# Recurrent block of a transformer kernel: GpSimd held back during one mixing step, receptance mixed before values, the next batch's norm moved, another order in batch 0

**Trace summary.** The page is one execution under the profiler, slowest core; times in us unless marked ns, Lnnn a source line. Parts: engine busy times, 40 slices in busy tenths (PEclk is TensorE's granted clock), DMA queues, the critical chain, the costliest instruction groups (busy, mean ns, idle before and its releaser), DMA issues. The chain is left out here.

```text
span 3747.7 us, 59797 instructions
## 1 busy us (share of the span) xinstructions
PE 3435.6 (92%) x23516; PEld 2628.5 (70%) x23516; DVE 2376.9 (63%) x2908; ACT 1828.8 (49%) x4242; POOL 2012.8 (54%) x1079
## 2 busy tenths in 40 slices
PE   8989999999999999789989998799976889898888
PEld 6878778777877887478877776788864555555544
DVE  2455665566566556667778876644525777887776
ACT  2145664565466456557667675544432333333322
POOL 2234765575566556335555655444444566666653
PEclk9999999999999999999999999999998999999989
DMA  4231211121112111210121111200030000000000
GB/s 146 90 127 46 81 57 58 57 75 64 46 67 71 49 54 56 76 55 30 35 68 58 41 49 45 89 23 23 18 129 6 12 18 2 17 18 18 12 18 12
DMA packets 114303, 188.80 MB, mean 50 GB/s; under 512 B 18416, under 2 KB 36848, under 8 KB 113520
## 3 DMA queue, kind: packets, MB, share of 16 engines
q1 hardware_dynamic: 111856, 180.89, 14.3%
q10 hardware_dynamic: 2176, 4.19, 0.3%
HBM read 159.89 MB, written 25.17 MB: 49 GB/s over the span
## 5 line engine op out<-in xcount | busy, mean ns | idle before, releaser
L1025 POOL TENSOR_TENSOR l_pr<-l_pr,l_inv 128x1024 f32<-128x1024 f32 x256 | 479.7, 1894 | 383.1 <-DVE l_inv L1087 383.1
L895 ACT ACTIVATE l_pr<-l_ps_s,l_top 128x512 f32<-128x512 f32 x512 | 348.0, 689 | 352.7 <-DVE l_top L1083 284.2
L2783 POOL TENSOR_TENSOR rec_rs<-rec_sE,rec_rT 128x1024 f32<-128x1024 f32 x128 | 310.5, 2427 | 278.8 <-DVE rec_sE L3279 221.5
L1529 POOL TENSOR_TENSOR tok_pr<-tok_pr,tok_ma 128x1024 f32<-128x1024 f32 x128 | 305.3, 2410 | 280.5 <-DVE tok_pr L1907 280.5
L1020 POOL TENSOR_TENSOR l_x_lo<-ahead_piece,l_x_hi 128x1024 fp32r<-128x1024 f32 (+1 forms) x97 | 294.0, 3031 | 154.2 <-ACT l_x_hi L879 154.2
L1083 DVE TENSOR_REDUCE l_top<-l_ps_s 128x2 f32<-128x1024 f32 x256 | 303.9, 1217 | 10.6 <-PE l_ps_s L669 10.5
L3279 DVE TENSOR_TENSOR_SCAN rec_sE<-rec_wE,rec_ps_v 128x1024 f32<-128x1024 f32 x128 | 292.6, 2286 | 5.5 <-POOL rec_rs L2783 1.1
L679 PE MATMUL l_ps_t<-l_ident,l_pr 128*128 128x128 f32 x2048 | 275.4, 277 | 10.8 <-POOL l_pr L1025 4.7
L679 PEld LDWEIGHTS l_ps_t<-l_ident,l_pr 128*128 128x128 f32 x2048 | 225.6, 141 | 77.9 <-issue 60.7
L1779 ACT ACTIVATE tok_pr<-tok_pr,tok_shift 128x256 f32<-128x256 f32 x512 | 253.7, 498 | 15.4 <-DVE tok_shift L1915 14.3
L630 PE MATMUL l_ps_b<-l_x_hi,l_w_lo 128*128 128x256 f32 x784 | 226.6, 289 | 0.0
(11 more groups left out here) (505 smaller groups left out, 9786.6 us busy)
## 6 DMA issues: line engine op xcount, KB each, us to landing
ahead_piece<-x SPq DMA_DIRECT2D x63, 512.0 KB, 3.9
ahead_piece<-in_c SPq DMA_DIRECT2D x63, 512.0 KB, 4.8
ahead_rows<-x SPq DMA_DIRECT2D x22, 512.0 KB, 4.5
ahead_piece<-in_L_w_qk SPq DMA_DIRECT2D x16, 512.0 KB, 6.4
x<-tok_xb SPq DMA_DIRECT2D x16, 512.0 KB, 2.8
l_xt<-in_xT SPq DMA_DIRECT2D x8, 512.0 KB, 6.4
l_ct<-in_cT SPq DMA_DIRECT2D x8, 512.0 KB, 7.3
l_xn<-in_x SPq DMA_DIRECT2D x8, 512.0 KB, 4.7
```

The costliest lines, as they stand in the source:

```text
L895: act.activation(pr[t][:, h, :], ps_s[:, t % 2, h, :], ACT.Exp, bias=top[:, t, h:h + 1], accum_out=mass[:, t, h:h + 1]).then_inc(exped, 1)
L1025: pool.tensor_tensor(pr[t][:, :, :], pr[t][:, :, :], inv[:, t, :].unsqueeze(2).to_broadcast([P, 2, FEAT]), ALU.mult).then_inc(scaled, 1)
L1529: pool.tensor_tensor(tile, tile, ma[u][:, :, :].rearrange("p t k -> p (t k)").unsqueeze(1).to_broadcast([P, 2, TT * TOK]), ALU.add).then_i ...
L2783: pool.tensor_tensor(rs[j % 2][:, :, :], sE[j % 2][:, :, :], rT[s][:, :, :], ALU.mult).then_inc(rs_made, 1)
```

**Starting point.**

| | us |
|---|---|
| median of 3 runs (lowest to highest) | 3755.86 (3751.63 to 3762.7) |
| the profiled execution | 3749.54 |
| its span | 3747.7 |
| of it, start of the recurrent block to the first scan step | 2764.8 to 2825.4 |
| TensorE busy in 2825 to 2942 (117 us, batch 0's steps) | 86.31 |
| TensorE busy in 3060 to 3180 (120 us, between batch 1 and 3) | 108.85, granted clock 0.93 |
| VectorE busy in 3060 to 3180 | 92.83 |
| GpSimd busy in 3060 to 3180 | 76.42 |
| ScalarE busy in 3060 to 3180 | 41.02 |
| VectorE starts unit SX of batches 3 to 6 at | 3038.95, 3150.89, 3261.57, 3373.43 |

**Reference program.**

```python
xa = _ln(x, ln1_w, ln1_b)
sx = jnp.concatenate([state[:, 1:2] - xa[:, :1], xa[:, :-1] - xa[:, 1:]], axis=1)
xxx = jnp.tanh((xa + sx * maa_x) @ maa_w1).reshape(b, l, 5, DM)
xxx = jnp.einsum('blfd,fde->blfe', xxx, maa_w2)
xm = xa[:, :, None] + sx[:, :, None] * (maa_stack + xxx)
xk, xw, xv, xr, xg = (xm[:, :, j] for j in range(5))
w = jnp.exp(-jnp.exp(time_decay + jnp.tanh(xw @ td_w1) @ td_w2)).reshape(b, l, h, s_)
r = (xr @ Wr.T).reshape(b, l, h, s_)
k = (xk @ Wk.T).reshape(b, l, h, s_)
v = (xv @ Wv.T).reshape(b, l, h, s_)
g = jax.nn.silu(xg @ Wg.T)
...
def step(s, rkvw):
    r_t, k_t, v_t, w_t = rkvw
    a = k_t[..., :, None] * v_t[..., None, :]
    out = jnp.einsum('bhi,bhij->bhj', r_t, u * a + s)
    s = a + w_t[..., :, None] * s
    return (s, out)
...
og = ((og - m) / jnp.sqrt(va + 1e-05)).reshape(b, l, e) * gn_w + gn_b
x1 = x + og * g @ Wo.T
xc = _ln(x1, ln2_w, ln2_b)
sx2 = jnp.concatenate([state[:, 0:1] - xc[:, :1], xc[:, :-1] - xc[:, 1:]], axis=1)
xk2 = xc + sx2 * ffn_maa_k
xr2 = xc + sx2 * ffn_maa_r
rr = jax.nn.sigmoid(xr2 @ Wfr.T)
kk = jnp.square(jax.nn.relu(xk2 @ Wfk.T))
return x1 + rr * (kk @ Wfv.T)
```

**Modification.** After its part of unit SX, GpSimd waits until VectorE's part of that unit is done. The r mixture is multiplied and added before the v mixture on VectorE and GpSimd (and its index among the mixtures' counts changes accordingly). GpSimd's unit Z:XR moves from slot 11 to slot 12. ScalarE's Z:LN moves from slot 9 to the end of slot 8. In the prologue D1 goes behind the Mv and Mr units, and the norm of batch 1 (A:LS, A:LN) and R0 of batch 0 are put into it; batch 0's lists are written anew around this.

```diff
--- before.py
+++ after.py
@@ -2395,33 +2395,33 @@
     NARROW_UNITS = tuple(n + h for pair in PAIRS.values() for n in pair for h in "01")
     Z_UNITS = ("E", "Q", "O0", "O1", "T0", "T1", "FK0", "FK1", "FR0", "FR1", "FV0", "FV1")
     NA, NZ = len(A_UNITS + NARROW_UNITS), len(Z_UNITS)
-    PROLOGUE = "LS LN T0 T1 SX XX0 XX1 Mwk0 Mw0 Mk0 Mwk1 Mw1 Mk1 D1 Mvr0 Mv0 Mr0 Mvr1 Mv1 Mr1 K0 K1 Mgd0 Mg0 D20 Mgd1 Mg1 D21 V0 V1"
+    PROLOGUE = "LS LN T0 T1 SX XX0 XX1 Mwk0 Mw0 Mk0 Mwk1 Mw1 Mk1 Mvr0 Mv0 Mr0 Mvr1 Mr1 Mv1 D1 K0 K1 Mgd0 Mg0 D20 Mgd1 Mg1 D21 A:LS V0 A:LN V1 R0"
     FIRST_TENSOR_SCHEDULE = (
-        "L:R0 L:R1", "A:T0 A:T1", "L:C L:G0", "A:XX0 A:XX1", "L:G1", "A:Mwk0 A:Mwk1", "A:D1 A:Mvr0", "A:K0 A:Mvr1", "A:K1",
-        "A:R0", "A:R1 A:Mgd0", "A:V0 A:Mgd1", "A:V1", "A:G0 B:T0 B:T1", "A:C A:G1 B:XX0 B:XX1", "B:Mwk0 B:Mwk1")
+        "L:R1 A:T0 A:T1", "L:C L:G0", "A:XX0 A:XX1", "L:G1", "A:Mwk0", "A:Mwk1", "A:Mvr0 A:Mvr1", "A:D1", "A:K0",
+        "A:K1 A:Mgd0", "A:R0 A:Mgd1", "A:R1", "A:V0", "A:V1 A:C B:T0 B:T1", "A:G0 B:XX0 B:XX1", "A:G1 B:Mwk0 B:Mwk1")
     TENSOR_SCHEDULE = (
         "A:D1 A:Mvr0", "Z:E A:Mvr1", "Z:Q A:K0", "A:K1 A:Mgd0", "A:R0", "Z:O0 A:Mgd1", "Z:O1 A:R1", "A:V0", "A:V1",
         "A:G0 Z:T0 Z:T1", "A:C B:T0 B:T1 A:G1", "Z:FK0", "Z:FK1 B:XX0 B:XX1", "Z:FR0 B:Mwk0", "Z:FR1 B:Mwk1 Z:FV0",
         "Z:FV1")
     FIRST_SCALAR_SCHEDULE = (
-        "L:R0 L:R1", "A:LN A:T0 A:T1", "L:G0", "A:XX0 A:XX1", "L:G1", "A:Mw0 A:Mk0 A:Mw1 A:Mk1", "A:D1 A:Mv0 A:Mr0",
-        "A:K0 A:Mv1 A:Mr1", "A:K1", "A:R0", "B:LN A:R1 A:Mg0 A:D20", "A:V0 A:Mg1 A:D21", "A:V1", "A:G0 B:T0 B:T1",
-        "A:G1 B:XX0 B:XX1", "B:Mw0 B:Mk0 B:Mw1 B:Mk1")
+        "L:R1 A:T0 A:T1", "L:G0", "A:XX0 A:XX1", "L:G1", "A:Mw0 A:Mk0", "A:Mw1 A:Mk1", "A:Mv0 A:Mr0 A:Mv1 A:Mr1", "A:D1",
+        "A:K0", "A:K1 A:Mg0 A:D20", "A:R0 A:Mg1 A:D21", "A:R1", "B:LN A:V0", "A:V1 B:T0 B:T1", "A:G0 B:XX0 B:XX1",
+        "A:G1 B:Mw0 B:Mk0 B:Mw1 B:Mk1")
     SCALAR_SCHEDULE = (
         "A:D1 A:Mv0 A:Mr0", "Z:E A:Mv1 A:Mr1", "Z:Q A:K0", "A:K1 A:Mg0 A:D20", "Z:N2 A:R0 B:LN", "Z:O0 A:Mg1 A:D21",
-        "Z:O1 A:R1", "A:V0", "A:V1", "Z:LN A:G0 Z:T0 Z:T1", "B:T0 B:T1 A:G1", "Z:XA Z:FK0", "Z:FK1 B:XX0 B:XX1",
+        "Z:O1 A:R1", "A:V0", "A:V1 Z:LN", "A:G0 Z:T0 Z:T1", "B:T0 B:T1 A:G1", "Z:XA Z:FK0", "Z:FK1 B:XX0 B:XX1",
         "Z:FR0 B:Mw0 B:Mk0", "Z:FR1 B:Mw1 B:Mk1", "")
     FIRST_GPSIMD_SCHEDULE = (
-        "A:LS L:RK", "", "A:SX", "", "", "", "A:Mw1 A:Mk1", "A:Mv1", "A:Mr1", "B:LS", "", "", "A:Mg1 A:RK", "", "B:SX",
+        "L:RK", "A:SX", "", "", "", "", "A:Mw1", "A:Mk1", "A:Mr1", "A:Mv1", "B:LS", "A:Mg1", "A:RK", "B:SX", "",
         "B:Mw1 B:Mk1")
     GPSIMD_SCHEDULE = (
-        "", "", "A:Mv1", "Z:N1 A:Mr1", "B:LS", "Z:O0", "Z:O1", "A:Mg1 Z:LS", "A:RK", "", "Z:X", "B:SX Z:XR", "", "Z:FK1",
+        "", "", "A:Mr1", "Z:N1 A:Mv1", "B:LS", "Z:O0", "Z:O1", "A:Mg1 Z:LS", "A:RK", "", "Z:X", "B:SX", "Z:XR", "Z:FK1",
         "", "B:Mw1 B:Mk1 Z:FV0 Z:FV1")
     FIRST_VECTOR_SCHEDULE = (
-        "A:LS", "", "", "A:SX L:C L:G0", "L:G1", "", "A:Mw1 A:Mk1", "A:Mv1", "A:Mr1", "B:LS", "", "", "A:V0 A:Mg1", "A:V1",
-        "A:G0 A:C A:G1 B:SX", "B:Mw1 B:Mk1")
+        "", "L:C A:SX", "L:G0", "", "L:G1", "", "A:Mw1 A:Mk1", "A:Mr1", "A:Mv1", "", "B:LS", "A:Mg1", "A:V0", "A:V1 A:C",
+        "B:SX A:G0", "A:G1 B:Mw1 B:Mk1")
     VECTOR_SCHEDULE = (
-        "", "Z:E", "A:Mv1", "Z:I A:Mr1", "Z:N3 B:LS", "", "A:Mg1", "Z:LS", "A:V0 A:V1", "A:G0", "A:C Z:X", "A:G1", "B:SX",
+        "", "Z:E", "A:Mr1", "Z:I A:Mv1", "Z:N3 B:LS", "", "A:Mg1", "Z:LS", "A:V0 A:V1", "A:G0", "A:C Z:X", "A:G1", "B:SX",
         "", "", "B:Mw1 B:Mk1 Z:FV0 Z:FV1")
     LAST_SCHEDULE = (
         "", "Z:E", "Z:Q Z:I", "Z:N1", "Z:N2", "Z:N3", "Z:O0", "Z:O1", "Z:LS", "Z:LN", "Z:T0 Z:T1 Z:X", "Z:XA Z:XR",
@@ -2567,7 +2567,10 @@
                             a_unit(b, s, unit)
 
             for unit in PROLOGUE.split():
-                a_unit(0, 0, unit)
+                if unit[:2] == "A:":
+                    a_unit(1, 1, unit[2:])
+                else:
+                    a_unit(0, 0, unit)
             step(-1, 1, STEPS - 1)
             body(0, 0, first_schedule)
             for b in range(1, LAST):
@@ -2586,7 +2589,7 @@
 
         def units_in_order():
 
-            names = [(0, n) for n in PROLOGUE.split()]
+            names = [(int(":" in n), n[2 * (":" in n):]) for n in PROLOGUE.split()]
             for b in range(LAST):
                 for stage, unit in (n.split(":") for n in " ".join(FIRST_TENSOR_SCHEDULE if b == 0 else TENSOR_SCHEDULE).split()):
                     if stage != "Z":
@@ -2617,7 +2620,7 @@
 
         def mixture(name):
 
-            return "wkvrg".index(name)
+            return "wkrvg".index(name)
 
         def mixed_in(name):
             return xm[{"k": 0, "w": 1, "g": 1, "v": 2, "r": 3}[name]]
@@ -2736,6 +2739,8 @@
                     pool.wait_ge(keeps(b, "T1"), kept_by(b, "T1"))
                     pool.wait_ge(a_filled, filled_by(b - 1, "C"))
                     pool.tensor_tensor(sx[:, :, :], xaT[:, :, 0:TOK], xaT[:, :, 1:TOK + 1], ALU.subtract).then_inc(shifted, 1)
+
+                    pool.wait_ge(mixed_x, of(b, 1, 0))
                 elif unit == "RK":
                     pool.wait_ge(keeps(b, "R1"), kept_by(b, "R1"))
                     pool.wait_ge(products, of(b, 5, 4))
```

**Predicted.** It took TensorE to set the recurrent block's pace, busy 109 of 120 us in the steady stretch. Gains of 19, 12 and 12 us made 43 gross; two thirds, 28 us, gave 3728 us, 8 times in 10 between 3708 and 3746.

**Effect.** The kernel now needs 1.8% less time.

The changed kernel takes 3690.05 us (median of 4 runs, 3686.69 to 3694.05) against 3755.6 us before: a ratio of 0.9824, 95% interval 0.9805 to 0.9843, or 65.6 us less. The profiled executions have spans of 3747.7 us before and 3692.2 us after. The recurrent block began 8.4 us later in the profiled run of after (2773.23 against 2764.80 us), for reasons outside the change; counted from its own start, the block went from 982.9 to 919.0 us, 63.9 us less.

A forecast was written before the change was run, and what follows sets the result against it.

The forecast's parts named there:

- The mixing: VectorE's four instructions of unit SX: with GpSimd held back, TensorE's five waits each drop about 3.9 us, 19 us gross.
- Two thirds of the removed waits kept: Whole recurrent block: part of each removed wait comes back at the next handover, so 28 of 43 us gross remain.
- The sum as a whole: Recurrent block: 19 us from mixing, 12 from R's wait, 12 from prologue and batch 0; 43 gross, 28 net.
- Batch 0: Prologue and batch 0: D1's waits of 5.5 and 8.7 us, batch 1's norm wait of 5.8; 12 of 20 us counted.
- The r projection's wait: TensorE's R waits 14.3 us in six waits for its mixture; with r first nearly all goes, 12 us gross.
- The strongest way to a slower end: GpSimd hands row products and XR over late: net 3 us more in five batches, batch 0 as much again, 3772 us.

**Why the prediction was wrong.**

**What set the outcome.** The kernel went from 3755.6 to 3690.05 us, 65.6 us less, where 28 us less was expected. The main cause is that GpSimd no longer works beside the four VectorE instructions that form the first mixture of each batch ("the mixing"): with GpSimd's wait alone (and its unit XR one slot later) put into the old kernel it took 3722.15 us against 3751.12, and with the wait alone taken out of the new one it took 24.5 us more. The second cause is the new order of batch 0: alone it gave 3730.1 us, 21.0 us less. Mixing r ahead of v alone gave 9.8 us. The three single gains sum to 59.8 us, the whole to 65.6. One part of the change was never run alone and the prediction gave it no term: ScalarE's norm Z:LN one slot earlier. It is in the three kernels in which TensorE's transposes no longer wait for that norm (8.5 us over five periods), and in none of the others. But in the same three kernels the row sums wait 5.7 us for GpSimd, and the first two single gains already come to 31.6 and 11.1 us over the five periods, against 39.2 us for the whole change, so no gain of its own is seen there.

**The mixing, expected to drop by 3.9 us in five periods.** Right: the four instructions went from 5.65 to 1.67 us. The assumption behind it, that GpSimd loses nothing by standing aside, held too: the row product and XR that had run beside the mixing took 2.35 and 2.17 us afterwards, and only 1.78 us of idle time came ahead of them. The Trainium skill, "SBUF — State Buffer", section "SBUF: two separate sides", says that VectorE and GpSimd share a pair of ports that one instruction holds for its whole length while the other engine blocks, and that a VectorE instruction with two inputs in SBUF takes part in this. The trace agrees: one of the four mixing instructions, which read rec_sx and rec_xaT, took up to 2584 ns where the median is 479, the four together lost 3.98 us beside GpSimd work of 2.17 and 2.53 us, and the scan, which reads one operand in PSUM, took 2.29 us beside GpSimd or not. That GpSimd's work is what slows the mixing is shown by the runs with and without the wait; that the ports are the reason rests on that page.

**Two thirds of the removed waits kept.** Near in number, but not by the path that was given. The prediction removed 31 us of waits in the steady part and kept 21; TensorE's idle time over the five periods fell by 18.3 us. In fact 37.0 us of waits went, 8.5 of them the wait for Z:LN that it had not counted, and about half was kept. What came back stands as waits of the output projection for the gating (1.7 us a period), of the next batch's transposes for rec_bonus (7.4 us in all, 2.8 before) and of the row sums (5.7 us).

**The sum as a whole, 43 us gross and 28 us net.** This failed, in two terms. First, the sum had no term for TensorE's clock; it treated a wait as worth its own length. In the old kernel the clock fell to 0.50 behind two or three waits in each period, once for 6 us of full work behind a wait of 2.39 us ahead of the r projection, so that the same 482 matmuls took up to 101.2 us; in the new one they take 94.55 in four of five periods. In the two profiled executions that is 20.9 us of the 39.2 us that five periods gained. This split holds for that pair only: the steady part of the old kernel had 483.2 instead of 495.0 us of matmuls in the trace of the kernel in which batch 0 alone was changed. But that the clock costs real time is shown by the kernel with all old waits and extra transposes in three of them: 40 matmuls more in a period, and 10.5 us faster. The row for it was there before the prediction: the granted clock of 0.93 in the steady stretch.

**Batch 0, counted as 12 of 20 us of waits, 8 net.** This is the second term that failed. The stretch from the first scan step to the middle of batch 1 shrank by 24.2 us: 19.1 us less idle time and 5.1 us less busy time. The prediction had added three waits of this stretch and the prologue and not TensorE's idle time in it, 42.7 of 163.5 us, in which eleven rows of its waits came to 1 us or more. The norm of batch 1 put in front, one of the three, was worth nothing: with it moved back, the kernel took 3689.46 us. Which of the other moves in batch 0 (R0 ahead of the first step, D1 behind other matmuls, C, G and the mixing one slot earlier) carries the gain was not tried one by one and stays open.

**The r projection's wait, expected to go nearly whole.** The wait went, most of the time did not: with the swap of r and v alone, TensorE's next job waited 1.7 us for the gating where the r projection had waited 2.4 us. Of the 11.1 us that the five periods gained, 7.1 came through the clock.

**The strongest way to a slower end** was that GpSimd, held back, would hand over its row products and XR late. It did not come. XR did not end before the matmuls that use the mixing, as was expected, but 0.6 us after them (3131.74 against 3131.14 us), and TensorE reached XR's product only then, at 3131.89. In the five periods no wait for XR has a row, and the row sums wait 5.7 us with GpSimd's wait and 5.7 us with that wait alone taken out; with the wait alone put into the old kernel they have no row there. The 3772 us given for this case is also off in its sum: five times 3 us and as much again on 3756 us is 3786.

**What to carry to other kernels.**

Before pricing a removed wait on TensorE, look at the granted clock in short pieces right behind it: a wait of 2.4 us cost another 1.6 to 3.0 us in the 16 matmuls behind it here, and a kernel whose period shows 0.93 has such a sum to give back. When two engines read on-chip memory at once, compare each one's duration alone and beside the other; if one loses and the other does not, try letting the one that loses nothing wait, even with a wait of its own. And for a stretch that is set out anew, begin with its idle time as a whole, not with the waits that the change names. Last, when a share of waits "comes back", name the waits that it comes back as: a right total can hide a removed wait that was not counted.

**What the runs showed of the hardware that was not expected.**

- Nearly the whole cost of working side by side fell on VectorE: its four instructions took 5.65 us instead of 1.67, while GpSimd's product took 2.53 us beside them and 2.35 alone, and XR 2.17 us in both cases.
- The clock of TensorE fell behind a wait of 2.39 us and not in the changed kernel behind one of 1.68 us, but the length of a wait did not decide it: in the changed kernel it fell once behind waits of 1.13 and 1.49 us, and in the kernel before it fell behind the transposes that follow the norm Z:LN, with waits of 1.7 and 1.1 us, in three of five periods. The periods of that one execution took 108.9 to 112.1 us.
- TensorE's clock made extra work pay: 40 more transposes in a period, 10.5 us less in all.
- The prologue took 60.6 us in the kernel before and 64.2 us in the kernel with extra transposes, whose only change lies behind it, and five steady periods under the same lists took 555.5 us in one trace and 549.0 in another. Differences of this size between single traces of this kernel are therefore not to be read.
